# A two-layer graph network on one core: one of four row-sum planes goes from VectorE to GpSimd, and fewer chunks are multiplied in native fp32

**Profiler page.** The page is one execution under the profiler, slowest core; times in us unless marked ns, Lnnn a source line. Parts: engine busy times, 40 slices in busy tenths (PEclk is TensorE's granted clock), DMA queues, the critical chain, the costliest instruction groups (busy, mean ns, idle before and its releaser), DMA issues.

```text
span 2363.7 us, 24607 instructions
## 1 busy us (share of the span) xinstructions
PE 2340.8 (99%) x9544; PEld 1703.7 (72%) x9544; DVE 2110.3 (89%) x1719; ACT 1039.2 (44%) x847; POOL 0.7 (0%) x7
## 2 busy tenths in 40 slices
PE   8999999999999999999999999999999999999999
PEld 4555566666777777777777777778788778888887
DVE  7999999999999989899899899898888888888887
ACT  2133232333343343333333333334766666666665
POOL 0000000000000000000000000000000000000000
PEclk9999999999999999999999999999999999999999
DMA  9878777776666666676676666667999999999997
GB/s 395 328 293 305 301 263 278 284 274 258 257 258 232 262 245 230 238 260 237 240 257 233 249 248 234 252 212 261 366 390 385 384 386 380 401 390 393 387 386 288
DMA packets 117764, 704.57 MB, mean 298 GB/s; under 512 B 13072, under 2 KB 14096, under 8 KB 42512
## 3 DMA queue, kind: packets, MB, share of 16 engines
q1 hardware_dynamic: 98496, 669.48, 74.2%
q10 hardware_dynamic: 19152, 33.53, 3.9%
HBM read 685.21 MB, written 17.74 MB: 297 GB/s over the span
## 4 chain that ended last, share of the span: by engine, by line
PE 93%; DVE 3%; DMA 2%; ACT 1%; issue 1%; SPq 0%; ACTq 0%; DVEq 0%
PE s_ps L574 22%; PE s_ps L590 17%; PE s_ps L582 17%; PE s_ps L584 17%; PE part_ps L584 5%; PE part_ps L582 5%; PE part_ps L590 5%; DMA raw<-adj 2%; DVE a_lo L413 1%; DVE acc L432 1%; DMA feat_f<-items 1%; PE nat L627 1%; ACT a_hi L275 1%; PE nat L609 1%; PE nat L607 1%
## 5 line engine op out<-in xcount | busy, mean ns | idle before, releaser
L275 ACT ACTIVATE a_hi<-raw 128x2048 fp32r<-128x2048 f32 (+2 forms) x491 | 902.7, 1842 | 849.9 <-PE part_ps L584 263.2
L413 DVE TENSOR_TENSOR a_lo<-raw,a_hi 128x2048 fp32r<-128x2048 f32 (+2 forms) x491 | 1077.2, 2198 | 211.5 <-ACT a_hi L275 209.3
L432 DVE TENSOR_TENSOR acc<-acc,raw 128x2048 f32<-128x2048 f32 (+1 forms) x360 | 795.1, 2209 | 11.4 <-DVE acc L432 0.5
L582 PE MATMUL s_ps<-a_hi,feat 128*128 128x512 f32 (+2 forms) x1924 | 791.4, 413 | 2.0 <-ACT a_hi L275 2.0
L584 PE MATMUL s_ps<-a_hi,feat 128*128 128x512 f32 (+2 forms) x1924 | 737.8, 385 | 0.0
L574 PE MATMUL s_ps<-raw,feat_f 128*128 128x512 f32 (+1 forms) x1312 | 576.6, 587 | 6.3 <-DMA raw<-adj 6.3
L590 PE MATMUL s_ps<-a_lo,feat 128*128 128x512 f32 (+2 forms) x1924 | 521.7, 390 | 10.3 <-DVE a_lo L413 9.7
L582 PEld LDWEIGHTS s_ps<-a_hi,feat 128*128 128x128 f32 (+1 forms) x1924 | 361.3, 188 | 112.3 <-issue 44.7
L574 PEld LDWEIGHTS s_ps<-raw,feat_f 128*128 128x128 f32 x1312 | 248.1, 190 | 263.6 <-issue 253.9
L590 PEld LDWEIGHTS s_ps<-a_lo,feat 128*128 128x128 f32 (+1 forms) x1924 | 351.8, 188 | 112.2 <-issue 25.4
L584 PEld LDWEIGHTS s_ps<-a_hi,feat 128*128 128x128 f32 (+1 forms) x1924 | 361.7, 188 | 87.3 <-issue 23.4
(11 more groups left out here) (56 smaller groups left out, 580.4 us busy)
## 6 DMA issues: line engine op xcount, KB each, us to landing
raw<-adj SPq DMA_DIRECT2D x587, 1024.0 KB, 6.8
raw<-adj SPq DMA_DIRECT2D x38, 768.0 KB, 6.0
raw<-adj_last SPq DMA_DIRECT2D x28, 544.0 KB, 4.0
x_and_d<-x1d ACTq DMA_DIRECT2D x20, 258.0 KB, 5.0
x_in<-x_and_d ACTq DMA_DIRECT2D x20, 258.0 KB, 8.0
feat_f<-items SPq DMA_DIRECT2D x20, 256.0 KB, 9.6
x_in<-xs ACTq DMA_DIRECT2D x20, 256.0 KB, 2.9
out<-res ACTq DMA_DIRECT2D x20, 256.0 KB, 6.1
```

The lines of the kernel that those rows point to most:

```text
L275: nc.scalar.activation(a_hi[:, st.s % SPLIT, 0:st.width], raw[:, st.slot, 0:st.width], ACT.Copy).then_inc(a_hi_ready, 1)
L413: nc.vector.tensor_tensor(a_lo[:, st.s % SPLIT, 0:st.width], raw[:, st.slot, 0:st.width], a_hi[:, st.s % SPLIT, 0:st.width].bitcast(f32), ...
L432: nc.vector.tensor_tensor(here, here, raw[:, st.slot, 0:st.width], ALU.add).then_inc(summed, 1)
L582: nc.tensor.matmul(out_, feat[0:rows, lo, t], high[0:rows, t * n:t * n + n], start=opens and t == 0, stop=False)
```

**Old kernel.**

| What | Value |
| --- | --- |
| Time, median of 3 (lowest, highest) | 2368.87 us (2363.96, 2370.43) |
| The profiled execution's time; its span | 2365.57 us; 2363.7 us |
| TensorE matmul (PE) busy | 2340.8 us, 99% |
| VectorE (DVE) busy | 2110.3 us, 89% |
| ScalarE (ACT) busy | 1039.2 us, 44% |
| GpSimd (POOL) busy | 0.7 us, 0% |
| Chain of waits that ended last | PE 93%, DVE 3%, DMA 2% |
| `a_lo<-raw,a_hi` on DVE (L413) | 491 instructions, 1077.2 us, mean 2198 ns |
| `acc<-acc,raw` on DVE (L432) | 360 instructions, 795.1 us, mean 2209 ns |
| `s_ps<-raw,feat_f` on PE, native (L574) | 1312 records, 576.6 us |

**Reference program.**

```python
# x: 10000x128, adj: 10000x10000, all fp32
h = relu(layernorm(x))
x = x + relu(adj @ (item_feat @ W_item.T + b_item) + (h @ W_user.T + b_user))

h = relu(layernorm(x))
rowsum = adj.sum(axis=1)
d = where(isinf(rowsum ** -0.5), 0, rowsum ** -0.5)
x = x + ((d[:, None] * adj * d[None, :]) @ h) @ W.T + b
```

**Patch.** Native chunks go from 164 to 114: of the blocks' columns 13, 16 and 18 in every turn, and 9 in turns 0 to 9 the other way round (now native). The plane sum of DVE keeps three planes, now in PSUM; GpSimd adds the fourth into an SBUF tile. The counts in `order_of` change, DVE sums a chunk before it converts features, and the PSUM banks are shared out anew (one `part_ps`, `sums_ps` in `h0_ps`).

```diff
-STAY_NATIVE = (11, 13, 14, 16, 17, 18)
+STAY_NATIVE = (11, 14, 17)
 def is_native(b, k):
-    return k in STAY_NATIVE or (1 <= k <= 8 and b <= k)
+    return k in STAY_NATIVE or (1 <= k <= 9 and b <= k)
 # order_of
-        if singles and lead >= 0 and len(order) > 1:
+        if singles and (lead >= 0 and len(order) > 1 or not order and not natives):
             order.append(singles.pop(0))
-            lead -= 2.3
+            lead -= 1.8
-        elif due(doubles, d) > due(natives, n):
+        elif due(doubles, d) > due(natives, n) and order:
             order.append(doubles.pop(0))
-            lead += 0.5
+            lead += 0.9
         elif natives:
             order.append(natives.pop(0))
-            lead += 0.6
+            lead += 1.2
 # memory
-    acc = sb("acc", [128, C * R])
+    acc_plane = sb("acc_plane", [128, R])
+    acc = nc.alloc_psum_tensor("acc", [128, 3, R], f32)
-    part_ps = [ps("part_ps0"), ps("part_ps1")]
-    nat, h0_ps, sums_ps = ps("nat"), ps("h0_ps"), ps("sums_ps")
+    part_ps, nat, h0_ps = ps("part_ps"), ps("nat"), ps("h0_ps")
+    sums_ps = h0_ps
 # SyncE, before a raw slot is loaded again
                     if old.p == 1:
                         sp.wait_ge(summed, old.g + 1)
+                        if old.tiles == C and old.pos >= 2:
+                            sp.wait_ge(plane_summed, old.planes)
 # GpSimd
+            def sum_plane(st):
+                if st.pos < 2 or st.tiles < C:
+                    return
+                n = st.cols
+                plane = acc_plane[:, 0:n]
+                if st.native:
+                    pool.wait_ge(raw_loaded[st.slot], 16 * st.loads)
+                    pool.wait_ge(summed, st.g)
+                else:
+                    pool.wait_ge(a_lo_ready, st.s + 1)
+                if st.pos == 2 or st.planes == planes_before(st.b) + 1:
+                    pool.wait_ge(plane_begun, st.b + 1)
+                else:
+                    pool.wait_ge(plane_summed, st.planes - 1)
+                nc.gpsimd.tensor_tensor(plane, plane, raw[:, st.slot, 3 * n:4 * n], ALU.add).then_inc(plane_summed, 1)
 # DVE, sum_chunk
-                    nc.vector.tensor_tensor(here, raw[:, first.slot, 0:st.width], raw[:, st.slot, 0:st.width],
-                                            ALU.add).then_inc(summed, 2)
+                    nc.vector.tensor_tensor(acc_plane[:, 0:n], raw[:, first.slot, 3 * n:4 * n],
+                                            raw[:, st.slot, 3 * n:4 * n], ALU.add).then_inc(plane_begun, 1)
+                    nc.vector.tensor_tensor(here, planes_of(first), planes_of(st), ALU.add).then_inc(summed, 2)
                     return
                 dve.wait_ge(summed, st.g)
-                nc.vector.tensor_tensor(here, here, raw[:, st.slot, 0:st.width], ALU.add).then_inc(summed, 1)
+                nc.vector.tensor_tensor(here, here, planes_of(st), ALU.add).then_inc(summed, 1)
                 if st.pos == NB - 1:
                     dve.wait_ge(summed, st.g + 1)
-                    nc.vector.tensor_tensor(acc[:, 0:2 * n], acc[:, 0:2 * n], acc[:, 2 * n:4 * n],
-                                            ALU.add).then_inc(folded, 1)
-                    dve.wait_ge(folded, st.b + 1)
+                    dve.wait_ge(plane_summed, st.planes)
                     dve.wait_ge(h0_turned, st.b + 1)
-                    nc.vector.tensor_tensor(total[:, 0:n], acc[:, 0:n], acc[:, n:2 * n],
+                    nc.vector.tensor_tensor(total[:, 0:n], acc[:, 0, 0:n], acc_plane[:, 0:n], ALU.add).then_inc(folded, 1)
+                    dve.wait_ge(folded, 2 * st.b + 1)
+                    nc.vector.tensor_tensor(total[:, 0:n], acc[:, 1, 0:n], total[:, 0:n], ALU.add).then_inc(folded, 1)
+                    dve.wait_ge(folded, 2 * st.b + 2)
+                    nc.vector.tensor_tensor(total[:, 0:n], acc[:, 2, 0:n], total[:, 0:n],
                                             ALU.add).then_inc(rows_summed, 1)
 # DVE, each step
                 if not st.native:
                     split_chunk(st)
+                if st.p == 1:
+                    sum_chunk(st)
                 for c in CONVERT_AT[st.g]:
                     convert(c)
-                if st.p == 1:
-                    sum_chunk(st)
```

More of the change, by code:

```diff
@@ L82 @@
 split_steps = []
+planes = 0
 for g, st in enumerate(STEPS):
@@ L85 @@
     st.slot, st.loads = g % RAW, g // RAW + 1
+    planes += st.p == 1 and st.pos >= 2 and st.tiles == C
+    st.planes = planes
     st.s = None
@@ L89, with planes_before @@
         split_steps.append(st)
+def planes_before(b):
+    return STEPS[b * NB].planes
 def step_at(p, b, k):
@@ L155, in gnn_kernel @@
     feat_at = (nc.sbuf_base + 31) // 32 * 32
-    feat = sb("feat", [128, SLOTS, C, F], f32r)
-    feat_f32 = nc.alloc_sbuf_tensor_at("feat_f32", [128, SLOTS, C, F], f32, offset=feat_at)
+    feat = [sb(f"feat{i}", [128, C, F], f32r) for i in range(SLOTS)]
+    feat_f32 = [nc.alloc_sbuf_tensor_at(f"feat_f32_{i}", [128, C, F], f32, offset=feat_at + i * C * F * 4)
+                for i in range(SLOTS)]
     raw = sb("raw", [128, RAW, C * R])
@@ L171, in gnn_kernel @@
     res = sb("res", [128, C, F])
-    wi_sb, wu_sb, w_sb = sb("wi_sb", [128, F]), sb("wu_sb", [128, F]), sb("w_sb", [128, F])
-    bi_sb, bu_sb, bl_sb = sb("bi_sb", [128, F]), sb("bu_sb", [128, F]), sb("bl_sb", [128, F])
+    wi_sb, wu_sb = sb("wi_sb", [128, F]), sb("wu_sb", [128, F])
+    bi_sb, bu_sb = sb("bi_sb", [128, F]), sb("bu_sb", [128, F])
+    w_sb, bl_sb = wu_sb, bu_sb
     ident = sb("ident", [128, P])
@@ L203, in gnn_kernel @@
     feat_hi_ready, feat_lo_ready = sem("feat_hi_ready"), sem("feat_lo_ready")
-    summed, folded, rows_summed = sem("summed"), sem("folded"), sem("rows_summed")
+    summed, plane_summed, plane_begun, folded, rows_summed = (sem(n) for n in (
+        "summed", "plane_summed", "plane_begun", "folded", "rows_summed"))
     s_ready, part_saved = sem("s_ready"), sem("part_saved")
@@ L215, in h2_target @@
     def h2_target(n):
-        return feat_f32[:, H2_LO[n]] if n < EARLY or n == NB - 1 else res
+        return feat_f32[H2_LO[n]] if n < EARLY or n == NB - 1 else res
     block = nc.Block()
@@ L237, in load_item @@
             def load_item(k):
-                sp.dma_start(feat_f32[:, ITEM_LO[k]], items[k]).then_inc(item_loaded[k], 16)
+                sp.dma_start(feat_f32[ITEM_LO[k]][:], items[k]).then_inc(item_loaded[k], 16)
             def load_h2(k):
@@ L242, in load_h2 @@
                 sp.wait_ge(chunk_used, step_at(1, NB - 1, OLD_ITEM[k]).g + 1)
-                sp.dma_start(feat_f32[:, H2_LO[k]], h2_dram[k]).then_inc(h2_loaded[k - EARLY], 16)
+                sp.dma_start(feat_f32[H2_LO[k]][:], h2_dram[k]).then_inc(h2_loaded[k - EARLY], 16)
             for st in STEPS:
@@ L263, in _ @@
                                     base=0, pattern=[[-1, P]], channel_multiplier=1).then_inc(ident_ready, 1)
+            def sum_plane(st):
[13 more added lines that the diff above has]
+                nc.gpsimd.tensor_tensor(plane, plane, raw[:, st.slot, 3 * n:4 * n], ALU.add).then_inc(plane_summed, 1)
+            for st in STEPS:
+                if st.p == 1:
+                    sum_plane(st)
         @block.scalar
@@ L284, in convert, with load_second_constants @@
                     act.wait_ge(h2_loaded[c.k - EARLY], 16)
-                nc.scalar.activation(feat[:, c.hi], feat_f32[:, c.lo], ACT.Copy).then_inc(feat_hi_ready, 1)
+                nc.scalar.activation(feat[c.hi][:], feat_f32[c.lo][:], ACT.Copy).then_inc(feat_hi_ready, 1)
             def load_constants():
-                for dst, src in ((wi_sb, wi), (wu_sb, wu), (w_sb, w), (bi_sb, bi), (bu_sb, bu), (bl_sb, bl)):
+                for dst, src in ((wi_sb, wi), (wu_sb, wu), (bi_sb, bi), (bu_sb, bu)):
+                    act.dma_start(dst[:], src).then_inc(consts_loaded, 16)
+            def load_second_constants():
+                act.wait_ge(x_used, NB)
+                for dst, src in ((w_sb, w), (bl_sb, bl)):
                     act.dma_start(dst[:], src).then_inc(consts_loaded, 16)
@@ L333, in tail1 @@
                             act.wait_ge(part_stored, 16 * (n - 1))
-                        nc.scalar.activation(part[:, 0:cols], part_ps[n % 2][:, 0:cols], ACT.Copy).then_inc(
+                        nc.scalar.activation(part[:, 0:cols], part_ps[:, 0:cols], ACT.Copy).then_inc(
                             part_saved, 1)
@@ L384, in _ @@
                     load_constants()
+                if st.turn == NB and st.pos == 12:
+                    load_second_constants()
                 if st.turn > NB and st.pos == 8:
@@ L405, in convert @@
                     dve.wait_ge(chunk_used, step_at(1, c.k, c.k).g + 1)
-                nc.vector.tensor_tensor(feat[:, c.lo], feat_f32[:, c.lo], feat[:, c.hi].bitcast(f32),
+                nc.vector.tensor_tensor(feat[c.lo][:], feat_f32[c.lo][:], feat[c.hi][:].bitcast(f32),
```

(35 more changed lines are left out.)

**After the run.** Run time went down by 0.83%.

| What | Before | After |
| --- | --- | --- |
| Median of 7 runs (lowest, highest) | 2368.8 us (2363.96, 2370.43) | 2347.53 us (2342.6, 2356.37) |
| Profiled execution; its span | 2365.57; 2363.7 us | 2349.59; 2347.7 us |
| PE busy / DVE busy / GpSimd busy | 2340.8 / 2110.3 / 0.7 us | 2313.4 / 2053.3 / 434.2 us |

The ratio is 0.9917, 95% interval 0.9898 to 0.9935: 0.8% faster, 21 us by the medians. The forecast was 34 us, or 1.4%.

The account below looks back on a forecast made before the run. The prediction took TensorE (PE) to bound pass 1, as long as DVE stays below it. 2368.9 us less 34 gave 2335 us, perhaps plus a microsecond or two of new stalls; range 2327 to 2350.

Parts of the forecast that it names:

- PE's own work: Pass 1: each of 50 chunks turned from native to split saves TensorE 0.67 us, 32 to 35 us in all.
- DVE must stay below PE: Pass 1: shortening PE's work shortens the kernel only while DVE stays below it; DVE's share falls from 0.90 to about 0.88.
- DVE's sum: DVE in pass 1: 114 us more for subtractions, 181 us back at additions, some 18 us extra; near 50 us lighter.
- The way to about 2450 us: Pass 1: GpSimd's add outlasts DVE's addition, delaying subtractions; at 0.8 us each, 272 us on DVE. Chance of slower 0.06.
- a microsecond or two of new stalls at turn ends: Ends of turns: new stalls that may come on top of the 2335 us, a microsecond or two.
- The rule on ports: DVE beside GpSimd reading SBUF: two SBUF inputs contend, at most one does not; no run showed it yet.

**Why the prediction held, and which term of it was too small.**

The forecast was 2335 us, in a range of 2327 to 2350; measured were 2347.53, and a gain of 21 us where 34 were forecast. The direction and the main cause were right, one term was mis-sized by about ten microseconds. That the time still lies in the range owes something to its width: it lies 2.5 us inside the upper end, and no term of the forecast reaches beyond some 2339.

**Main cause of the gain: PE's own work.** The prediction priced each native chunk (multiplied as fp32 straight from `raw`) that turns into a split one (`a_hi` from ScalarE, `a_lo` from VectorE, called DVE) at 0.67 us of TensorE (PE), 32 to 35 us for the 50. It measured 0.71: turns 11 to 18 fell from 89.3 to 87.2 us each, for three chunks. With the stalls in the middle of six turns taken out by swapping two chunks in their order, pass 1 (the first 20 turns) ended 35.0 us earlier than before. That this is the forecast gain almost to the microsecond is partly luck. 31.3 us of it came from the native chunks: 45 of them at 0.71, and nothing from the five in turns 0 and 19. The other 3.6 us came from the lighter DVE at the two ends of pass 1, where the prediction had expected nothing. For the turns between, PE bound pass 1, as was said: with GpSimd's add kept but all 164 native chunks back, DVE was busy 158 of 200 us, turns 1 to 18 took what they had taken, and the time was 2364 us, ratio 0.998.

**The offload pays for it.** The prediction said that DVE must stay below PE. With 114 native chunks and DVE adding the fourth plane itself in an instruction of its own (340 additions, 228 us), the kernel took 2418 us in its one execution: DVE was busy 196 of 200 us. So the offload alone is worth 2 us, the fewer native chunks alone, in this form, cost 52, and both together gain 21. How much of the 52 us belongs to the separate instruction was not measured; an estimate from start to start on DVE, 0.07 us more for each of 340 additions, is 24 us.

**DVE's sum held.** Forecast: 50 us lighter. Measured: 57 (2110.3 to 2053.3). The three-plane addition in PSUM was priced at the 1753 ns of the same size in SBUF and took 1758.

**GpSimd's add did not outlast DVE's.** The way to about 2450 us needed an add that outlasts DVE's addition and holds back the next subtraction. The add took 1.27 to 1.31 us for 512 columns beside the 1.76 of DVE's addition, begun as a rule just after it, and no subtraction `a_lo` waited for one.

**The step that failed: "a microsecond or two of new stalls at turn ends".** The new stalls took 11.5 us of pass 1, and in the middle of turns 3, 4, 5, 7, 8 and 10 (of 20 chunks each, places 0 to 19). There DVE's norm chain (the small instructions that end in `shift`) and eight activations of ScalarE come before the `a_hi` that PE needs after place 13, and place 13 holds a native chunk, 3.4 us of PE's work. PE ran dry, for 2.9 us up to 838.6 us in turn 10, and from 838.3 to 841.7 us its granted clock was 0.50, that is 1.2 GHz. Swapping that chunk with its successor gave all 11.5 us of pass 1 back (2339.7 us, by the medians 7.9 us less). A second cause sits in the first: released by the end of an addition, GpSimd's add of this native chunk ran into the norm chain and held one tiny `TENSOR_SCALAR` for 1.14 us instead of 0.17. Delaying the add alone gave 5.2 us back (2343.0 us).

Neither a native chunk at place 13 nor the held instruction is enough for a stall. The kernel before had the native chunk there in turn 10, and its next `a_hi` was done 1.1 us before PE used it. With all 164 native chunks back and the add kept, turn 10 had both, the native chunk and an instruction held for 1.16 us, and took 89.2 us as before. The new order gives PE less to do in reserve: in turns 8 and 10 a chunk with one product (2.7 us) stands ahead of the native one, where the old order has a chunk with two (5.4 us). That this is the whole reason is not shown: turn 5 has a chunk with two products there and still lost 1.2 us with the add delayed. The prediction had looked for contention only at the large subtractions, and had read PE's busy share of a stretch, not whether each wait inside a turn stays covered.

**The rule on ports.** The prediction took from the Trainium skill that a DVE instruction with at most one SBUF input does not contend with a GpSimd instruction that reads SBUF, and left out the exception. The Trainium skill (SBUF — State Buffer, "Who interferes with whom") says that `tensor_scalar` may run in a mode that takes the port pair it shares with GpSimd, and that whoever issues second is then blocked for the whole of the other's instruction. The trace agrees: the stretched instruction ends within 0.04 us of GpSimd's add in all six turns, longer by 0.95 to 0.98 us each. It says too that a DVE instruction with at most one SBUF input, outside such modes, does not contend, and the 310 adds that ran beside the PSUM addition alone took at most 1.31 us.

**Pass 2** added 7.4 us in the profiled execution, by late landings of `part`. That is not shown to come from the change: executions with the same pass 2 program took 717.6 to 727.9 us. By the medians less was lost there: pass 1 ended 23.5 us earlier in the profiled execution, and the medians are 21.3 us apart.

**What to carry to other kernels.**

When the bounding engine has no slack, an offload from another engine pays only by what it allows on the first one; price both halves together, and try each alone to know which bounds. After an order of work is retuned, look at each long chain of the other engines (here the norm chain and eight activations) and ask how much work the bounding engine has in reserve while it runs. A GpSimd instruction released by the end of a DVE instruction runs beside whatever DVE does next, so look at what that is in every position, and at the tiny instructions too.

**What the runs showed of the hardware.**

- A `TENSOR_SCALAR` of 12 columns on DVE, SBUF to SBUF in fp32, took 1.13 to 1.15 us beside a GpSimd add that had begun some 0.17 us before it, and 0.17 without. The two-input instruction just ahead of it, begun 0.03 us before the add, took its usual 0.17.
- DVE's 512-wide subtraction with two SBUF inputs and GpSimd's add slowed each other, and the one that began second was the slower. 12 of the 340 adds began 0.2 us into such a subtraction; they took 1.59 to 1.61 us where the others of that size took 1.29, and the subtraction kept its 0.68. One of them on GpSimd in the changed kernel:

```profile
185.09 1.61 POOL L294 TENSOR_TENSOR acc_plane<-acc_plane,raw 128x512 f32<-128x512 f32 x1 [0.45 <-DVE acc L480]
```

and DVE beside it:

```profile
184.86 0.68 DVE L448 TENSOR_TENSOR feat<-feat_f,feat 128x512 fp32r<-128x512 f32 x1
185.46 1.76 DVE L480 TENSOR_TENSOR acc<-acc,raw 128x1536 f32<-128x1536 f32 x1
```

Once, in turn 0, the add had begun first. It took its usual 1.26 us, and DVE's subtraction took 1.38 instead of 0.68:

```profile
40.99 1.38 DVE L448 TENSOR_TENSOR feat<-feat_f,feat 128x512 fp32r<-128x512 f32 x1 [0.57 <-ACT feat L320]
...
40.56 1.26 POOL L294 TENSOR_TENSOR acc_plane<-acc_plane,raw 128x512 f32<-128x512 f32 x1 [0.60 <-DVE acc L480]
```

- Short waits of PE can cost more than themselves. With the add delayed, PE waited 1.97 us in turn 10, and from 834.3 to 837.7 us its granted clock was 0.51 (1.2 GHz). Waits of like length did not always do this: the kernel before waited 2.06 us in turn 19 and its clock stayed at 2.4 GHz.
